# GpSimd makes the cosine product and its mirror; three normalisations move into the inverse transform

**Trace summary.** How to read it: one execution, slowest core, us unless ns; L and a number is a source line. 1 busy time by engine, 2 the same in 40 slices (tenths; PEclk the granted TensorE clock), 3 DMA queues, 4 the chain that set the end, 5 groups by cost and what they waited for, 6 DMA issues and landing times.

```text
span 26634.2 us, 417659 instructions
## 1 busy us (share of the span) xinstructions
PE 22485.3 (84%) x126340; PEld 17192.7 (65%) x126340; DVE 18672.2 (70%) x22541; ACT 16109.8 (60%) x31745; POOL 15424.3 (58%) x7633
## 2 busy tenths in 40 slices
PE   7888888888888888888888888888888888888888
PEld 6566665666656666566665666656666566666666
DVE  7667676676766767667676676766767667676676
ACT  6565665656656566565665656656566565665655
POOL 5565565655656555565555555555555556555565
PEclk9999999999999999999999999999999999999999
DMA  1111111111111111111111111111111111101111
GB/s 21 37 26 37 24 25 37 26 37 24 25 37 26 37 24 25 37 26 37 24 25 37 26 37 24 25 37 26 37 24 25 36 26 37 29 22 36 26 37 31
DMA packets 952915, 796.01 MB, mean 30 GB/s; under 512 B 70450, under 2 KB 861138, under 8 KB 951604
## 3 DMA queue, kind: packets, MB, share of 16 engines
q1 hardware_dynamic: 951668, 780.04, 13.2%
HBM read 138.57 MB, written 134.22 MB: 10 GB/s over the span
## 4 chain that ended last, share of the span: by engine, by line
PE 39%; DVE 23%; ACT 15%; issue 10%; DMA 5%; SPq 4%; DVEq 2%; POOL 2%; ACTq 0%; POOLq 0%
DVE arena L953 5%; DVE parts L947 5%; DMA arena<-arena 4%; PE ps L369 3%; PE ps L337 3%; SPq L1320 3%; PE ps L1117 3%; PE ps L384 2%; DVE ps L500 2%; PE ps L420 2%; PE ps L621 2%; PE ps L1030 2%; PE ps L1032 2%; PE ps L1164 2%; ACT arena L427 2%
## 5 line engine op out<-in xcount | busy, mean ns | idle before, releaser
L993 POOL TENSOR_TENSOR arena<-arena 128x1152 f32<-128x1152 f32 x2080 | 5635.1, 2743 | 554.4 <-ACT arena L981 527.2
L1293 POOL TENSOR_TENSOR parts<-arena,vectors 64x520 fp32r<-64x520 f32 x2048 | 2917.6, 1425 | 4117.5 <-ACT parts L1178 4038.2
L581 POOL TENSOR_TENSOR arena<-arena 128x1024 f32<-128x1024 f32 x2048 | 3972.2, 1975 | 144.0 <-DVE arena L533 144.0
L569 POOL TENSOR_TENSOR arena<-arena 128x1024 f32<-128x1024 f32 x1024 | 2397.0, 2363 | 2382.7 <-ACT arena L447 2122.4
L981 ACT ACTIVATE arena<-ps 128x512 f32<-128x512 f32 (+1 forms) x6240 | 2773.6, 527 | 1644.7 <-DVE arena L953 1273.2
L947 DVE TENSOR_REDUCE parts<-ps 128x128 fp32r<-128x1152 f32 x2080 | 2842.5, 1367 | 376.4 <-PE ps L913 373.1
L913 PE MATMUL ps<-parts 128*128 128x128 f32 x18720 | 2765.3, 293 | 311.6 <-ACT parts L963 298.4
L953 DVE TENSOR_REDUCE arena<-arena 128x128 f32<-128x1152 f32 x2080 | 2835.6, 1363 | 1.0
L1117 PE MATMUL ps<-parts,w_conv 128*128 128x512 f32 x9216 | 2760.2, 445 | 10.8 <-DVE parts L1238 10.8
L913 PEld LDWEIGHTS ps<-parts 128*128 128x128 f32 x18720 | 2487.4, 199 | 342.0 <-ACT parts L963 301.1
L929 PE MATMUL ps<-tables,arena 128*128 128x128 f32 x18720 | 2417.1, 275 | 77.9 <-POOL arena L993 77.9
(11 more groups left out here) (172 smaller groups left out, 48911.5 us busy)
## 6 DMA issues: line engine op xcount, KB each, us to landing
arena<-arena SPq DMA_DIRECT2D x2048, 128.0 KB, 2.5
x_chan<-x_dram SPq DMA_DIRECT2D x512, 256.0 KB, 4.3
out_dram<-x_chan SPq DMA_DIRECT2D x512, 256.0 KB, 3.9
arena<-arena SPq DMA_DIRECT2D x384, 152.0 KB
arena<-arena SPq DMA_DIRECT2D x128, 384.0 KB, 8.4
arena<-arena SPq DMA_DIRECT2D x384, 108.0 KB, 2.6
arena<-arena SPq DMA_DIRECT2D x64, 512.0 KB, 5.1
arena<-arena SPq DMA_DIRECT2D x64, 480.0 KB, 7.1
```

What stands on the lines that cost most here:

```text
L569: pool.tensor_tensor(pr[:, QK_DVE + r], qs[:, r].unsqueeze(3).broadcast_to(shape), kf[:, QK_DVE + r].unsqueeze(2).broadcast_to(shape), ALU ...
L581: pool.tensor_tensor(pv[:, r], pb[:, r].unsqueeze(4).broadcast_to(shape), v[:, r].unsqueeze(2).broadcast_to(shape), ALU.mult).then_inc(s_p ...
L993: pool.tensor_tensor(d, e, win, ALU.mult).then_inc(s_filt_products, 1)
L1293: pool.tensor_tensor(lay3(XW2[mu % 2], XPW)[part_], x_rows, vec_of("unit")[part_].unsqueeze(2).broadcast_to([C, 4, XPW]), ALU.mult).then_i ...
```

**Timings so far.**

| what | value |
|---|---|
| profiled execution | 26636.11 us |
| its span | 26634.2 us |
| TensorE, matmuls | 22485.3 us (84%) |
| VectorE | 18672.2 us (70%) |
| ScalarE | 16109.8 us (60%) |
| GpSimd | 15424.3 us (58%) |
| mean granted TensorE clock | 0.916 |

**Task.**

```python
fm = dyn_filter(mag, mag_f)
fp = dyn_filter(phase, phase_f)
filtered = fm * jnp.cos(fp) + 1j * (fm * jnp.sin(fp))
fft_out = jnp.fft.irfft2(filtered, s=(h, w), norm='ortho')
x = x + fft_out
xn2 = layernorm(jnp.transpose(x, (0, 2, 3, 1)), norm2_g, norm2_b)
xn2 = jnp.transpose(xn2, (0, 3, 1, 2))
y = hardswish(dwconv3(conv1x1(xn2, ffn1_w), ffn_dw_w))
...
return x + y
```

**Patch.** The products with the cosine (ZA) and the mirrored copy of them in ZB are made by GpSimd (`e_pool`), the copy as a multiplication by one; VectorE and ScalarE keep the sine's. TensorE waits for the two mirrors on two semaphores. The normalisation matmuls of chunks 0, 1 and 2 are issued between the chunks of the second half, after the chunks that `CENTRED_AT` and `VARIANCE_AT` list, into banks 6 and 7; VectorE's scalings of the three stand after the additions that `SCALED_AT` lists. ScalarE's order in stage f is as before. The borders of XP are zeroed after the first addition instead of after the last.

```diff
         def e_pe(pe, im):
             for g in range(NG):
-                pe.wait_ge(s_rotated, im * 2 * NCP + 2 * (g // 2) + 2)
+                pe.wait_ge(s_im_rotated, im * NCP + g // 2 + 1)
+                pe.wait_ge(s_re_rotated, im * NCP + g // 2 + 1)
...
                 i.then_inc(s_idft_w_made, 1)
+                for stage, ready in ((centre4, CENTRED_AT), (variance4, VARIANCE_AT)):
+                    if k in ready:
+                        stage(pe, im, ready.index(k))
+
+        CENTRED_AT, VARIANCE_AT, SCALED_AT = (3, 8, 13), (4, 9, 14), (7, 12, 15)
...
                 act.wait_ge(s_im_made, im * NCP + p + 1)
-                act.activation(za[:, KX:P, chans(p)], zb[:, 1:KX - 1, chans(p)], ACT.Copy, scale=-1.0).then_inc(s_rotated, 1)
-                act.wait_ge(s_re_made, im * NCP + p + 1)
-                act.activation(zb[:, KX:P, chans(p)], za[:, 1:KX - 1, chans(p)], ACT.Copy).then_inc(s_rotated, 1)
+                act.activation(za[:, KX:P, chans(p)], zb[:, 1:KX - 1, chans(p)], ACT.Copy, scale=-1.0).then_inc(s_im_rotated, 1)
+
+        def e_pool(pool, im):
+            zac, zbc = (a.rearrange("p (c j) -> p c j", j=P) for a in (ZA, ZB))
+            for p in range(NCP):
+                pool.wait_ge(s_cos_made, im * NCP + p + 1)
+                pool.tensor_tensor(za[:, 0:KX, chans(p)], angle_of(p), mag_of(p), ALU.mult).then_inc(s_re_made, 1)
+                pool.wait_ge(s_re_made, im * NCP + p + 1)
+                pool.tensor_tensor(zbc[:, chans(p), KX:P], zac[:, chans(p), 1:KX - 1],
+                                   vec_of("unit").unsqueeze(2).broadcast_to([P, CP, P - KX]), ALU.mult).then_inc(s_re_rotated, 1)
...
-                dve.wait_ge(s_cos_made, im * NCP + p + 1)
-                dve.tensor_tensor(za[:, 0:KX, chans(p)], angle_of(p), mag_of(p), ALU.mult).then_inc(s_re_made, 1)
...
-            dve.memset(xpv[:, 0:H + 2:H + 1, :], 0.0).then_inc(s_image_borders_zeroed, 1)
-            dve.memset(xpv[:, 1:H + 1, 0:XPW:XPW - 1], 0.0).then_inc(s_image_borders_zeroed, 1)
-
+                if k == 0:
+                    dve.memset(xpv[:, 0:H + 2:H + 1, :], 0.0).then_inc(s_image_borders_zeroed, 1)
+                    dve.memset(xpv[:, 1:H + 1, 0:XPW:XPW - 1], 0.0).then_inc(s_image_borders_zeroed, 1)
+                if k in SCALED_AT:
+                    n = SCALED_AT.index(k)
+                    scale4(dve, im, n, n, 0)
+
+
+        BANK_CEN4, BANK_VAR4 = 6, 7
+        NEARLY = 3
+
+        def centre4(pe, im, k):
+            pe.wait_ge(s_x2_done, im * NCH + k + 1)
+            if later(k):
+                pe.wait_ge(s_scaled4, im * NCH + k)
+            pe.matmul(bank(BANK_CEN4), CEN, XC[:, bass.ds(k * CH, CH)], start=True, stop=True).then_inc(s_centred4, 1)
+
+        def variance4(pe, im, k):
+            pe.wait_ge(s_square4, im * NCH + k + 1)
+            pe.matmul(bank(BANK_VAR4), ONE, SQE, start=True, stop=True).then_inc(s_var4, 1)
+
+        def scale4(dve, im, k, u, rnd):
+            dve.wait_ge(s_rstd4, im * NCH + k + 1)
+            if later(k, 2):
+                r = rnd - 1 if u < 2 else rnd
+                dve.wait_ge(s_rows_moved[(u - 2) % 4], (im * (NCH // 4) + r + 1) * 64)
+            dve.scalar_tensor_tensor(out=XNE[u % 2], in0=bank(BANK_CEN4), scalar=vec_of("n2g"), in1=RSE, op0=ALU.mult,
+                                     op1=ALU.mult).then_inc(s_scaled4, 1)
...
-                norm = not isinstance(k, int) or k < NCH
+                norm = not isinstance(k, int) or NEARLY <= k < NCH
...
@@ -1418,6 +1446,7 @@
                 pipeline(pool, a_pool, im)
                 c_pool(pool, im)
                 filter_loop(pool, d_pool, im)
+                e_pool(pool, im)
                 f_pool(pool, im)
```

More of the change, by code:

```diff
@@ L297, in build @@
         s_re_made = sem("s_re_made")
-        s_rotated = sem("s_rotated")
+        s_im_rotated = sem("s_im_rotated")
+        s_re_rotated = sem("s_re_rotated")
         s_idft_h_copied = sem("s_idft_h_copied")
@@ L1133, in step @@
                     pe.wait_ge(s_x2_done, (im + 1) * NCH)
-                    if later(k):
-                        pe.wait_ge(s_scaled4, im * NCH + k)
-                    pe.matmul(bank(0), CEN, XC[:, bass.ds(k * CH, CH)], start=True, stop=True).then_inc(s_centred4, 1)
+                    centre4(pe, im, k)
                 for m, y in first:
@@ L1139, in step @@
                 if norm:
-                    pe.wait_ge(s_square4, im * NCH + k + 1)
-                    pe.matmul(bank(1), ONE, SQE, start=True, stop=True).then_inc(s_var4, 1)
+                    variance4(pe, im, k)
                 for m, y in second:
@@ L1190, in step @@
                     act.wait_ge(s_centred4, im * NCH + k + 1)
-                    act.activation(SQE, bank(0), ACT.Square).then_inc(s_square4, 1)
+                    act.activation(SQE, bank(BANK_CEN4), ACT.Square).then_inc(s_square4, 1)
                 for m, y in second:
@@ L1204, in step @@
                     act.wait_ge(s_var4, im * NCH + k + 1)
-                    act.activation(RSE, bank(1), ACT.Ln, bias=vec_of("eps")).then_inc(s_ln4, 1)
+                    act.activation(RSE, bank(BANK_VAR4), ACT.Ln, bias=vec_of("eps")).then_inc(s_ln4, 1)
                     act.wait_ge(s_ln4, im * NCH + k + 1)
@@ L1250, in step @@
                 if norm:
[L1251 to L1256, removed]
+                    scale4(dve, im, k, u, rnd)
                 for m, y in second:
```

**Forecast.** TensorE was taken to bound both halves of the inverse transform, then a serial normalisation chain without overlap. Shortening 36.4 to 26.4 us saves 10 us an image, 320 over 32; less a little for row split, 26340 us, between 26285 and 26430.

**After the run.** New time over old: 0.9872, so faster.

The changed kernel takes 26310.0 us (median of four runs, 26298.24 to 26324.55), against 26649.64 for the kernel before on the same chip: ratio 0.9872, 95% interval 0.9855 to 0.989. It is faster by 340 us, or 10.6 us for each of the 32 images; the two profiled spans, 26634.2 and 26317.8 us, differ by 316, 9.9 us an image.

A forecast was written before the change was run, and what follows sets the result against it.

The forecast's parts named there:

- TensorE sets the pace in the first half: First half of the inverse transform: matmuls without a gap, 3.6 us per eight channels; freeing VectorE and ScalarE brings nothing itself.
- GpSimd keeps up: First half: GpSimd's cosine product and mirror, 520 and 504 elements at 2.4 to 2.7 ns, about 2.8 us a pair.
- The first pair ends about when it did: Start of the inverse transform: GpSimd's first product and mirror end about when they did before the change.
- Six matmuls of 0.91 us more in the second half: Second half: six added matmuls of 0.91 us count toward chunk 12 leaving TensorE 16.1 us into that half.
- 0.6 us of waiting for the first scaling: Second half: about 0.6 us of waiting, counted toward chunk 12 leaving TensorE at 16.1 us.
- Bias of chunk 1 at 18.3 us: After chunk 12: its addition (0.70), chunk 1's scaling (0.76) and bias (0.73) end 18.3 us after the second half began.
- scaling of chunk 2 at 26.4 us: From chunk 1's bias, 5.08 us to first conv rows and 2.98 to scaling's end: 26.4 instead of 36.4 us.
- A little off the gain for VectorE's later row split: VectorE splits rows later; a little is taken off the 320 us gain, giving 26340 us expected.
- The sum of 320 us: Whole gain from the overlap: 10 us an image over 32 images.

**Why the prediction was right.**

The prediction was 26340 us, from 26285 to 26430, and the median was 26310.0. The main cause of the gain is the overlap of the normalisations of chunks 0 and 1, the first two of the image's 16 pieces, with the second half of the inverse transform. From the start of that half to the first convolution an image took 37.58 us before and 27.61 after, and 9.97 x 32 = 319 us. With the cosine product and its mirror put back on VectorE and ScalarE the kernel kept the gain (0.9875 of the time before, against 0.9872); with these on GpSimd and no normalisation moved it had none (0.9995, interval 0.9985 to 1.0005).

- TensorE sets the pace in the first half, so freeing VectorE and ScalarE there brings nothing: right. The first half took 31.69 us before and 31.44 after. It was said to run without a gap until the second half starts at 1498.00 us; its matmuls end at 1497.23, and VectorE's last copy (0.70 us) stands between. The changed kernel has the same copy there, so the sum is as it was.
- GpSimd keeps up, about 2.8 us for a pair of product and mirror against 3.6 of TensorE's: right, with some luck in the 2.8. The two took 1.55 and 1.18 us on average in the second image, 2.73 together. Undisturbed ones took only 1.29 and 1.03, about 2.5 and 2.0 ns an element against the 2.4 to 2.7 that were expected; the rest is waiting for VectorE, which the prediction did not have.
- The first pair ends about when it did: a small miss. The first matmul of the inverse transform came 6.43 us after ScalarE's table load instead of 5.91. GpSimd's first mirror took 1.61 to 1.62 us in each of the 32 images, against a median of 1.03 for all mirrors: it stood behind a product of VectorE. These 0.59 us are more than the whole delay of 0.52. The first half gave 0.25 back, since TensorE's clock rose at the same moment after the table load as before (10.29 and 10.24 us), and so less of that half, 3.85 us instead of 4.33, ran at a granted clock of 0.50.
- Six matmuls of 0.91 us more in the second half, and 0.6 us of waiting for the first scaling: right. The four that count here, ahead of chunk 12, took 0.86, 0.92, 1.10 and 0.92, and TensorE sat idle for 0.64 us until that scaling ended. Chunk 12 left TensorE after 1505.27 - 1488.95 = 16.32 us; 16.1 was expected.
- Bias of chunk 1 at 18.3 us and scaling of chunk 2 at 26.4 us after the second half began, where the latter stood at 36.4: measured 18.46 and 26.50. What lies between, the move of the rows (5.1 us) and then ScalarE's copy, Ln and Exp with VectorE's scaling (3.0), did not change, since ScalarE's order did not: it takes the Ln of chunk 2 only after chunk 1's rows have moved.
- A little off the gain for VectorE's later row split: not needed. From the end of the scaling to the end of the matmul ahead of the first convolution it took 2.18 us before and 2.19 after. The sum of 320 us had been cut by 12 us for it. About 9 us, (0.52 - 0.25) x 32, were lost at the start of the inverse transform instead, so the 308 us that were left stand near the measured gain in part by luck.
- The third moved normalisation is not needed for this sum, and brings nothing: with chunks 0 and 1 alone moved the kernel took 26296.2 us (0.9877 of the kernel before), with all three 26310.0 (0.9872), and with chunk 0 alone 26457.27 (0.9937).

The cut price of a matmul is a part of the overlap. Centring and variance of chunks 0 and 1 took 6.43 us when they stood alone: 1.14 us each for chunk 0 at a granted clock of 1.00, and 2.06 and 2.09 for chunk 1 at 0.50, after TensorE had done nothing for 2 us. Between the chunks, at 1.00, the four took 3.80 us. The Trainium skill says on "TensorE: Matmul & The Clock Gate", Part 1, that an idle TensorE falls to half of its clock. The trace agrees. By the durations of chunk 0, the clock makes about 2.06 + 2.09 - 2 x 1.14 = 1.87 of the 9.87 us that an image gained up to the bias of chunk 1 (an estimate); a run that parts the clock from the rest of the overlap was not made.

The stretches as the images show them add up to 9.8 us an image, 315 us, the difference of the profiled spans (316). The medians differ by 340. The profiled execution of the kernel before (26636.11 us) lies 13.5 below its median, that of the changed kernel (26319.65) 9.7 above, and these 23 us are the difference between 340 and 316; executions of the changed kernel lie up to 26 us apart. The kernel before, timed 13 times more on another occasion, had a median of 26631.58.

**What to carry to other kernels.**

Look for the stage border where a short serial chain (matmul, activation, matmul, activation, scaling) runs with TensorE idle, and put its first links between the matmuls of the stage before, as soon as their inputs are there. The gain is about the chain, less the matmuls that are added ahead of its end: here 13.76 us from the end of the second half to the bias of chunk 1 (which ended 28.33 us after that half's start, of which the half took 14.57), less 3.80, where 9.87 were measured. Follow the chain to what it really waits for: links that stand behind another wait (here the third normalisation, behind the move of chunk 1's rows) need not be moved. Work taken off an engine that does not set the pace is worth nothing by itself, and it can delay the first step of a stage: here by 0.52 us an image, as the two engines that share the work waited for each other.

**What had not been expected of the hardware.**

VectorE waited for GpSimd, and GpSimd for VectorE, while both worked on SBUF. The timeline of the changed kernel, second image (start us, us, engine, line, operation, output and input, count):

```profile
1452.99 1.08 DVE L1093 SCALAR_TENSOR_TENSOR arena<-arena 128x520 f32<-128x520 f32 x1 [0.85 <-ACT arena L1057]
...
1453.92 0.42 DVE L1082 TENSOR_SCALAR arena<-arena 128x520 f32<-128x520 f32 x1
...
1454.33 1.29 POOL L1073 TENSOR_TENSOR arena<-arena 128x520 f32<-128x520 f32 x1 [5.35 <-ACT arena L1063]
...
1454.81 1.73 DVE L1093 SCALAR_TENSOR_TENSOR arena<-arena 128x520 f32<-128x520 f32 x1 [0.48 <-ACT arena L1057]
...
1455.70 1.62 POOL L1075 TENSOR_TENSOR arena<-arena,vectors 128x504 f32<-128x504 f32 x1
...
1456.39 1.22 DVE L1082 TENSOR_SCALAR arena<-arena 128x520 f32<-128x520 f32 x1
...
1457.28 1.48 POOL L1073 TENSOR_TENSOR arena<-arena 128x520 f32<-128x520 f32 x1
...
1457.60 2.09 DVE L1093 SCALAR_TENSOR_TENSOR arena<-arena 128x520 f32<-128x520 f32 x1
```

All of GpSimd's mirrors (L1075) in the changed kernel, ns, min/median/max:

```profile
L1075 POOL TENSOR_TENSOR arena<-arena,vectors x256: 1027/1029/1624, 633.2 to 26111.0; 128x504 f32<-128x504 f32 x128
```

The same product of VectorE (L1093) took 1.08 us alone, and 1.73 and 2.09 beside GpSimd. The slow ones end 0.92 and 0.93 us after GpSimd's product does (1454.33 + 1.29 = 1455.62, and 1454.81 + 1.73 = 1456.54; 1457.28 + 1.48 = 1458.76, and 1457.60 + 2.09 = 1459.69). They overlap with it for 0.81 and 1.16 us and yet end equally long after it, 0.89 to 0.93 us in all 64 cases of the 32 images: this fits a wait until GpSimd had finished, and not a slower run beside it. The clamp (L1082) behaves in the same way: 0.42 us alone, 1.22 beside GpSimd's mirror, with 0.29 of it after the mirror's end.

GpSimd waits too. Its mirror at 1455.70 began on record while VectorE's product ran, took 1.62 us where 1.03 is the median, and ended 0.78 us after that product. In all 32 images the first mirror ends 0.77 to 0.78 us after it.

The Trainium skill states on "SBUF — State Buffer", Who interferes with whom, that a VectorE instruction with two SBUF inputs contends with a GpSimd instruction that reads SBUF, that one in a mode that uses both ports contends with GpSimd as well, and that the later one blocks for the whole of the earlier. The trace agrees, for the product and, if the clamp is in such a mode, for the clamp.

The waits are on the path in one place, the first mirror of each image: TensorE's first matmul waits for it. Without its 0.59 us above the median the mirror would have ended at 1456.73 instead of 1457.32 (an estimate), and the first matmul would not have come later than before. Behind it TensorE sets the pace, and the waits fit beside it. The whole of GpSimd's part, alone in the kernel, left the time where it was (0.9995 of the time before).
